# Key blocks of 128 for rows picked by matmul in a graph network, with the last keys of three table parts in one matmul

## The chip, the cores and the metric

The kernel runs on one core of a Trainium2 chip: five engines (TensorE for matmuls, VectorE, ScalarE, GpSimd, SyncE) with instruction streams of their own that meet at semaphores, an on-chip memory of 128 partitions, and a matmul accumulator (`PS`, eight banks). Times are microseconds (us) of the device for one execution. The time of a kernel is the median of its runs; the trace is of one more execution.

## What is computed

A graph of 3125 nodes and 103125 edges goes through two layers: an equivariant one (per-edge weights from a small network, messages, means over edges, batch norms, done twice), then two relational convolutions, each with a residual and a layer norm at the end of its layer. The part that matters here is the relational convolution, run once from 16 to 32 features and once from 32 to 16:

```python
def _rgcn_layer(x, src, dst, edge_type, W, root, bias):
    out = x @ root + bias
    x_src = x[src]
    for r in range(W.shape[0]):
        mask = (edge_type == r).astype(x.dtype)
        s = segment_sum(x_src * mask[:, None], dst, num_segments=x.shape[0])
        cnt = segment_sum(mask, dst, num_segments=x.shape[0])
        agg = s / jnp.clip(cnt, 1.0)[:, None]
        out = out + agg @ W[r]
    return out
...
x = _layernorm(x + _L0_gnn_ref(x, edge_attr_48, edge_attr_3, ...), axis=-1)
x = _layernorm(x + _L1_gnn_ref(x, edge_index, edge_type_8, W1, root1, b1, W2, root2, b2), axis=-1)
```

## The kernel before

Edges are laid out in 202 groups of 512 (4 tiles of 128). Four passes go over all groups, one for each sum over edges; passes 3 and 4 are the two relational convolutions, and the first two are not touched by the change.

In passes 3 and 4 a message is the row of the edge's source node, times the matrix of its relation, times a weight. Most groups get that product ready-made: a table `y1_d` (or `y2_d`) of every node times every relation's matrix is built ahead of the pass and stored, and GpSimd gathers its rows by index, four indirect DMAs for a group (line 419 in pass 3, line 461 in pass 4). The rest of the groups are **picked** instead, without a gather: VectorE compares the edges' source keys with the key numbers on the partitions (one-hots, `key_onehots3` and `key_onehots4`), TensorE multiplies the node table, cut into three bf16 parts, with these one-hots (`pick_rows3`, `pick_rows4`), VectorE masks the result by the block of nodes that the source lies in (`mask_picked3`, `mask_picked4`), TensorE multiplies with all relations' matrices (`relate3`, `relate4`) and VectorE selects the edge's relation (`select_relation`). In pass 3 the first group of every 8 is picked, 25 in all; in pass 4 three of every 10 (places 0, 3 and 7), 60 in all.

The node table of pass 3 holds 392 keys, in 4 blocks of 98; that of pass 4 holds 784 keys, in 7 blocks of 112. Each block needs one matmul for each of the three parts: 12 and 21 for a pick, each over 512 edges, all into one accumulator bank.

Every group then goes the same way. VectorE scales the gathered rows (`scale_rows`, line 1414) or selects the picked ones; the message is cut into three bf16 parts with casts on ScalarE and subtractions on VectorE; VectorE multiplies them into a stack of one-hots of the target's block (`stack3`, line 1455; `stack4`, line 1531), and writes one-hots of the target's place in its block (`low`); TensorE adds stack times one-hots into the sums (`scatter3`, line 641: 24 matmuls; `scatter4`, line 694: 12). In pass 4 ScalarE writes half of the `low` one-hots (line 973).

The order is written out by hand. `turn3` runs over 8 groups, `pair4` over 20. TensorE picks two to three picks ahead, between the scatters of other groups. GpSimd's gathers go into a ring of buffers, 4 groups deep in pass 3 and 7 in pass 4; a gather into a used buffer waits until VectorE has scaled the group that lay there. SyncE loads the keys of a pick, one row of 512 copied to as many partitions as a block has keys, as soon as the one-hots before are made (`load_keys`). The one-hot buffers of a pass are also four deep: `rests3` and `rests4` on VectorE and `masks4` on ScalarE wait for the scatter four groups back.

At the entrance of pass 3 VectorE makes the normalized rows `x1`, TensorE transposes them to `x1t`, multiplies them into the table `y1` (line 603; evacuated by VectorE and ScalarE and stored by SyncE) and with the root matrix (line 610). The picks' table is cut from `x1` itself, whose rows lie by key already: a cast on ScalarE (line 904), a subtraction on VectorE (1432), a cast (910), a subtraction (1436). At the entrance of pass 4 ScalarE makes `ht` from the sums (line 946); TensorE multiplies it into `y2` (line 676), then transposes it block by block for the picks' table (line 682).

## Time and profile before

| | us |
|---|---|
| median of 3 runs | 4136.02 |
| lowest and highest run | 4133.83, 4138.2 |
| the profiled execution | 4139.28 |
| its span, first to last instruction | 4137.2 |
| TensorE busy in the span | 3723.5 |
| VectorE busy | 3692.2 |
| ScalarE busy | 3154.2 |
| GpSimd busy | 2949.2 |

The profile gives, for each engine, when an instruction ran, on what tiles and from which line, what ended the idle time before it, and the clock that TensorE was granted. "issue" is time in which an engine waited for nothing that the profile shows. Busy time of TensorE is the time in which matmuls were under way, and they overlap, so that the duration of one is longer than the distance to the next. Passes 3 and 4 lie at some 2390 to 3345 us and 3345 to 4126 us of the span. A line number is that of the kernel before.

### The profile page before, as it was taken

How to read it: one execution, taken by the hardware profiler on the slowest of the kernel's cores; microseconds unless marked ns; L12 is line 12 of the kernel's file. 1: busy time of each engine (PE TensorE's matmuls, PEld its weight loads, DVE VectorE, ACT ScalarE, POOL GpSimd, SP SyncE). 2: the span in 40 equal slices, each digit the busy share in tenths (PEclk: the TensorE clock that was granted, in tenths of full speed). 3: DMA queues.
4: the chain of work that ended last, by engine and by line, in shares of the span. 5: the costliest groups of instructions: out<-in, count | busy, mean ns of one | idle time of the engine just before them, and what ended most of it. 6: DMA issues, size and time to landing. Idle time of an engine off the chain costs nothing.

```text
span 4137.2 us, 87821 instructions
## 1 busy us (share of the span) xinstructions
PE 3723.5 (90%) x22594; PEld 2275.4 (55%) x22594; DVE 3692.2 (89%) x10412; ACT 3154.2 (76%) x7709; POOL 2949.2 (71%) x2900
## 2 busy tenths in 40 slices
PE   7999999999997777777767789999999989999997
PEld 5777777777774333333333345555555545555554
DVE  8999999999998999999999877787778778888887
ACT  7999999999996898888888745455455557777776
POOL 6666666666663777777777567777777757777776
PEclk9999999999998889999999899999999999999999
DMA  3222222222221112111111111111111111111111
GB/s 70 46 45 45 46 44 45 46 45 45 45 44 38 37 41 41 39 41 40 41 40 40 33 50 19 19 19 17 19 19 19 16 37 27 25 26 26 25 25 16
DMA packets 219731, 144.96 MB, mean 35 GB/s; under 512 B 71049, under 2 KB 218927, under 8 KB 219537
## 3 DMA queue, kind: packets, MB, share of 16 engines
q0 software_dynamic: 92544, 37.95, 9.8%
q1 hardware_dynamic: 94688, 79.34, 7.0%
q10 hardware_dynamic: 32432, 26.95, 2.2%
q8 instruction: 21, 0.34, 0.0%
q14 instruction: 46, 0.37, 0.0%
HBM read 111.87 MB, written 32.12 MB: 35 GB/s over the span
## 4 chain that ended last, share of the span: by engine, by line
POOL 39%; PE 32%; issue 15%; DVE 10%; DMA 3%; ACT 1%; DVEq 0%; SPq 0%; ACTq 0%; POOLq 0%
POOL rows L419 28%; PE PS L477 20%; POOL rows L461 10%; PE PS L504 6%; DMA rows<-y_d,cidx_i 2%; PE PS L493 2%; PE PS L482 2%; DVE ysb L1445 1%; PE PS L641 1%; DVE prod L1403 1%; DVE prod L1178 1%; DVE ysb L1455 1%; DVE stk L1162 1%; DVE msg L1320 1%; DVE hids L1531 0%
## 5 line engine op out<-in xcount | busy, mean ns | idle before, releaser
L477 PE MATMUL PS<-low,stk 128*116 128x392 bf16 (+1 forms) x7272 | 1421.6, 345 | 271.8 <-DVE stk L1162 271.5
L477 PEld LDWEIGHTS PS<-low,stk 128*116 128x116 bf16 (+1 forms) x7272 | 819.9, 124 | 730.8 <-DVE stk L1162 373.9
L419 POOL DMA_INDIRECT rows<-in_x,ysb x808 | 847.3, 1049 | 407.5 <-DVE prod L1178 219.2
L419 POOL DMA_INDIRECT rows<-row_d,ysb x808 | 794.9, 984 | 299.5 <-issue 245.0
L419 POOL DMA_INDIRECT rows<-y_d,cidx_i x708 | 716.1, 1011 | 261.3 <-issue 209.1
L461 POOL DMA_INDIRECT rows<-y_d,cidx_i x568 | 587.9, 1035 | 200.8 <-issue 171.5
L1178 DVE TENSOR_TENSOR prod<-PS,rows 128x640 f32<-128x640 f32 x808 | 627.5, 819 | 23.5 <-PE PS L504 4.2
L1162 DVE TENSOR_TENSOR stk<-high,part 128x464 bf16<-128x464 bf16 (+1 forms) x1212 | 463.0, 410 | 0.2
L787 ACT ACTIVATE ldist<-k,s_lo 128x392 bf16<-128x392 f16 x808 | 436.1, 610 | 8.7 <-DVE ysb L1091 1.3
L641 PE MATMUL PS<-low,stk 128*128 128x392 bf16 x2448 | 421.4, 330 | 16.7 <-DVE stk L1455 16.5
L641 PE MATMUL PS<-ysb 128*128 128x392 bf16 x2400 | 412.1, 330 | 6.9 <-DVE ysb L1455 6.9
L781 ACT ACTIVATE ddist<-k,d_lo 128x196 bf16<-128x196 f16 x808 | 363.1, 449 | 0.0
L930 ACT ACTIVATE part<-rest 128x128 bf16<-128x128 f32 x202 | 62.6, 310 | 376.2 <-DVE rest L1136 376.2
L641 PEld LDWEIGHTS PS<-low,stk 128*128 128x128 bf16 x2448 | 237.9, 98 | 195.1 <-DVE stk L1455 28.6
L641 PEld LDWEIGHTS PS<-ysb 128*128 128x128 bf16 x2400 | 234.3, 98 | 176.3 <-DVE ysb L1455 11.2
L1148 DVE TENSOR_SCALAR low<-k,s_lo 128x784 bf16<-128x784 f16 x808 | 317.9, 415 | 0.0
L1320 DVE TENSOR_REDUCE msg<-prod 128x32 f32<-128x640 f32 x404 | 311.2, 813 | 0.0
L778 ACT ACTIVATE dist<-k,s_hi 128x116 bf16<-128x116 f16 x808 | 309.8, 383 | 0.0
L1194 DVE TENSOR_REDUCE msg<-prod 128x40 f32<-128x640 f32 x404 | 309.7, 806 | 0.0
L808 ACT ACTIVATE low<-ldist 128x1568 bf16<-128x1568 bf16 x202 | 302.0, 1495 | 0.1
L504 PE MATMUL PS<-w2b_s,hids 49*128 49x320 f32 x1616 | 280.8, 466 | 10.1 <-DVE prod L1178 10.1
L504 PE MATMUL PS<-w2a_s,hids 49*128 49x320 f32 x1616 | 275.4, 459 | 8.2 <-DVE prod L1178 8.2
(234 smaller groups left out, 6715.4 us busy)
## 6 DMA issues: line engine op xcount, KB each, us to landing
hid_d<-hids ACTq DMA_DIRECT2D x404, 64.0 KB
hids<-hid_d SPq DMA_DIRECT2D x202, 128.0 KB
attr<-in_attr SPq DMA_DIRECT2D x202, 112.0 KB
rows<-y_d,cidx_i POOLq DMA_INDIRECT x1276, 2.4
rows<-in_x,ysb POOLq DMA_INDIRECT x808
rows<-row_d,ysb POOLq DMA_INDIRECT x808
hi_r<-srow_d SPq DMA_DIRECT2D x85, 128.0 KB, 3.2
key_r<-srow_d SPq DMA_DIRECT2D x60, 112.0 KB, 2.8
```

The source lines that it names most:

```text
L419: eng.indirect_dma_start(rows[r][:, u * (width + room) + room:(u + 1) * (width + room)], None, table, bass.IndirectOffsetOnAxis(idx[:, g * ...
L461: eng.indirect_dma_start(rows4[r][:, u * NS:(u + 1) * NS], None, y2_d, bass.IndirectOffsetOnAxis(cidx_i[:, g * TILE_G + u:g * TILE_G + u + ...
L477: last = mm(PS[0:cols, ACC + half, 0:LO8], stk[b][:, part_, u * cols:(u + 1) * cols], low[b][:, u, half * LO8:(half + 1) * LO8], start=Fal ...
L504: last = mm(PS[:, WP + 2 * h + u, 0:NW1], t[at, h * P:(h + 1) * P], w2[at, :], start=True, stop=True)
L641: last = mm(PS[:, ACC + half, 0:LO8], stk3[m][:, part_, u * P:(u + 1) * P], low3[m][:, u, half * LO8:(half + 1) * LO8], start=False, stop= ...
L778: last = act(dist[:, u * cols:(u + 1) * cols], k16[:, kcol:kcol + cols], ACT.Abs, bias=hi[:, tile(g, u)], scale=-1.0)
L781: last = act(ddist[:, u, :], k16[:, K_IOTA:K_IOTA + LO16], ACT.Abs, bias=d_lo16[:, tile(g, u)], scale=-1.0)
L787: last = act(ldist[:, u, :], k16[:, K_IOTA:K_IOTA + LO8], ACT.Abs, bias=LOW[n][0][:, tile(g, u)], scale=-1.0)
L1148: v.tensor_scalar(low[b][:, u, 0:width], k16[:, K_IOTA:K_IOTA + width], lo[:, tile(g, u)], None, ALU.is_equal)
L1162: last = v.tensor_tensor(stk[b][:, m, 0:w * a].rearrange("p (t h f) -> p t h f", h=a, f=f), high[b][:, 0:w * a].rearrange("p (t h f) -> p ...
L1178: v.tensor_tensor(prod[:, h, :].rearrange("p (t j i) -> p t j i", t=2, j=nj), PS[:, WP + 2 * h:WP + 2 * h + 2, 0:NW1].rearrange("p t (j i) ...
L1320: last = v.tensor_reduce(mv[:, 2 * h:2 * h + 2, :], pv, AX, ALU.add)
```

## The change

The node tables of the picks are cut into blocks of 128 keys: 392 = 3 x 128 + 8 and 784 = 6 x 128 + 16. The full blocks are multiplied as before, three matmuls each. For the few keys that are left, the last 32 columns of the transposed rows are repeated into a new tile `ends`, which is transposed as the last block, so that the same 32 keys stand on partitions 0 to 31, 32 to 63 and 64 to 95. `tails` copies the second part of the table onto the second of these bands of the first part and the third part onto the third, and the key numbers of that block name a key in all three bands (keys that a full block already holds have none). One matmul over 96 partitions then adds the last keys of all three parts. A pick has 3 x 3 + 1 = 10 matmuls in pass 3 and 6 x 3 + 1 = 19 in pass 4.

The one-hots keep their number of instructions (4 and 7) and cover all 128 partitions, and so do the key loads. In pass 3 blocks of 128 no longer agree with the layout of `x1`, so the table is now made from four transposes of `x1t` and `ends`, behind the root matmuls. VectorE makes `ends` in pass 3, ScalarE in pass 4.

On TensorE, at the entrance of pass 3, from the root matmuls (the first row) to the end of the first pick (`sh` holds its one-hots, `s_hi` and `s_lo` the table's parts, `k` the identity); before:

```order
L610 MATMUL PS<-x1t,rr_s 128x392 x2
L620 MATMUL PS<-sh,s_hi 128x512
L620 MATMUL PS<-sh,s_lo 128x512
L620 MATMUL PS<-sh,s_hi 128x512 x2
L620 MATMUL PS<-sh,s_lo 128x512
L620 MATMUL PS<-sh,s_hi 128x512 x2
L620 MATMUL PS<-sh,s_lo 128x512
L620 MATMUL PS<-sh,s_hi 128x512 x2
L620 MATMUL PS<-sh,s_lo 128x512
L620 MATMUL PS<-sh,s_hi 128x512
```

and now:

```order
L612 MATMUL PS<-x1t,rr_s 128x392 x2
L618 MATMUL PS<-k,x1t 128x128 x3
L618 MATMUL PS<-k,ends 128x128
L628 MATMUL PS<-sh,s_hi 128x512
L628 MATMUL PS<-sh,s_lo 128x512
L628 MATMUL PS<-sh,s_hi 128x512 x2
L628 MATMUL PS<-sh,s_lo 128x512
L628 MATMUL PS<-sh,s_hi 128x512 x2
L628 MATMUL PS<-sh,s_lo 128x512
L628 MATMUL PS<-sh,s_hi 128x512
L630 MATMUL PS<-sh,s_hi 128x512
```

Four transposes stand between the root matmuls and the first pick, and the pick ends with a single matmul from another line (630).

On VectorE at the same place, from the copy of `x1t` to the first masked pick; before:

```order
L1425 COPY x1t<-PS 128x392
L1430 COPY ysb<-PS 98x512 x8
L1432 TENSOR_TENSOR prod<-x,s_hi 98x512
L1367 TENSOR_SCALAR sh<-key_r,k 98x512 x4
L1436 TENSOR_TENSOR s_hi<-prod,s_lo 98x512
L1383 SCALAR_TENSOR_TENSOR picked<-hi_r,k,PS 128x512
```

and now:

```order
L1439 COPY x1t<-PS 128x392
L1444 COPY ysb<-PS 98x512 x8
L1445 COPY ends<-x1t 128x128
L1381 TENSOR_SCALAR sh<-key_r,k 128x512 x4
L1455 TENSOR_TENSOR prod<-PS,s_hi 128x512
L1457 TENSOR_TENSOR s_hi<-prod,s_lo 128x512
L1452 COPY s_hi<-s_lo 32x128
L1452 COPY s_hi<-s_hi 32x128
L1397 SCALAR_TENSOR_TENSOR picked<-hi_r,k,PS 128x512
```

The copy into `ends` and the first one-hots come ahead of the two subtractions, which read the transposes in `PS`, and the two copies of the tails stand behind them.

On TensorE inside the loop of pass 4, the end of a pick and what follows (a scatter in one row, then the product with the relations' matrices); before:

```order
L704 MATMUL PS<-sh,s_hi 128x512 x2
L704 MATMUL PS<-sh,s_lo 128x512
L704 MATMUL PS<-sh,s_hi 128x512 x2
L704 MATMUL PS<-sh,s_lo 128x512
L704 MATMUL PS<-sh,s_hi 128x512 x2
L704 MATMUL PS<-sh,s_lo 128x512
L704 MATMUL PS<-sh,s_hi 128x512
L691 REGISTER_ALU
L694 MATMUL PS<-low,stk 128x392 x12
L714 MATMUL PS<-rw2c,ysb 128x128 x4
```

and now:

```order
L714 MATMUL PS<-sh,s_lo 128x512
L714 MATMUL PS<-sh,s_hi 128x512 x2
L714 MATMUL PS<-sh,s_lo 128x512
L714 MATMUL PS<-sh,s_hi 128x512 x2
L714 MATMUL PS<-sh,s_lo 128x512
L714 MATMUL PS<-sh,s_hi 128x512
L715 MATMUL PS<-sh,s_hi 128x512
L701 REGISTER_ALU
L704 MATMUL PS<-low,stk 128x392 x12
L725 MATMUL PS<-rw2c,ysb 128x128 x4
```

The last two of the three matmuls over the seventh block are gone, and nothing has moved around them; every pick of both passes ends like this. GpSimd's instructions are the same ones in the same order.

The diff, cut:

```diff
-KEYS = 112
+BLOCKS, BLOCKS3, TAIL = LO4 // P + 1, LO8 // P + 1, 32
...
-        tab_rest = prod[0:KEYS, :, :].rearrange("p a n -> p (a n)")[:, 0:LO4 // KEYS * P]
-        tab = [t[0:KEYS, 0:LO4 // KEYS * P // 2].bitcast(bf16).rearrange("p (c n) -> p c n", n=P)
+        tab_rest = prod[:, :, :].rearrange("p a n -> p (a n)")[:, 0:BLOCKS * P]
+        tab = [t[:, 0:BLOCKS * P // 2].bitcast(bf16).rearrange("p (c n) -> p c n", n=P)
...
-        tab3 = [t[0:CH, 0:C8 * P // 2].bitcast(bf16).rearrange("p (c n) -> p c n", n=P) for t in (s_hi8, s_lo8, s_hi4)]
-        tab3_rest = prod[0:CH, :, :].rearrange("p a n -> p (a n)")[:, 0:C8 * P]
+        tab3 = [t[:, 0:BLOCKS3 * P // 2].bitcast(bf16).rearrange("p (c n) -> p c n", n=P) for t in (s_hi8, s_lo8, s_hi4)]
+        tab3_rest = prod[:, :, :].rearrange("p a n -> p (a n)")[:, 0:BLOCKS3 * P]
+        ends = sb("ends", [P, P])
...
-        key_r, hi_r = sb("key_r", [KEYS, GROUP], f16), sb("hi_r", [P, GROUP], f16)
-        key_oh = sh[0:KEYS, :, :].rearrange("p t c -> p (t c)")[:, 0:BLOCKS * GROUP // 2].bitcast(bf16)\
+        key_r, hi_r = sb("key_r", [P, GROUP], f16), sb("hi_r", [P, GROUP], f16)
+        key_oh = sh[:, :, :].rearrange("p t c -> p (t c)")[:, 0:BLOCKS * GROUP // 2].bitcast(bf16)\
...
-        key_oh3 = key_oh[0:CH, 0:C8, :]
+        key_oh3 = key_oh[:, 0:BLOCKS3, :]
...
-        key_oh4 = [key_oh, ysb[0:KEYS, 0:BLOCKS * GROUP // 2].bitcast(bf16).rearrange("p (c e) -> p c e", c=BLOCKS)]
+        key_oh4 = [key_oh, ysb[:, 0:BLOCKS * GROUP // 2].bitcast(bf16).rearrange("p (c e) -> p c e", c=BLOCKS)]
...
-                rows_, line = (CH, srow3_d) if m == 0 else (KEYS, srow4_d)
-                eng.dma_start(key_r[0:rows_, :], line[0:1, at].broadcast_to([rows_, GROUP])).then_inc(s_key[m], 16)
+                line = srow3_d if m == 0 else srow4_d
+                eng.dma_start(key_r[:, :], line[0:1, at].broadcast_to([P, GROUP])).then_inc(s_key[m], 16)
...
             def load_blocks(m, t):
...
+            eng.wait_ge(s_ends, 1)
+            for c in range(BLOCKS3):
+                of = x1t[:, c * P:(c + 1) * P] if c < BLOCKS3 - 1 else ends[:, :]
+                last = nc.tensor.transpose(PS[:, 7, c * P:(c + 1) * P], of, k(Q_ID, P))
+            last.then_inc(s_ttr3, 1)
...
             def pick_rows3(t, blocks):
...
                 for c in blocks:
-                    for q in range(3):
-                        last = mm(PS[:, 6, :], tab3[q][:, c, :], key_oh3[:, c, :], start=c == 0 and q == 0,
-                                  stop=c == C8 - 1 and q == 2)
-                if blocks[-1] == C8 - 1:
+                    if c < BLOCKS3 - 1:
+                        for q in range(3):
+                            mm(PS[:, 6, :], tab3[q][:, c, :], key_oh3[:, c, :], start=c == 0 and q == 0, stop=False)
+                    else:
+                        last = mm(PS[:, 6, :], tab3[0][0:3 * TAIL, c, :], key_oh3[0:3 * TAIL, c, :], start=False, stop=True)
+                if blocks[-1] == BLOCKS3 - 1:
                     last.then_inc(s_pick[0], 1)
...
-            eng.wait_ge(s_tleft3, 2)
+            eng.wait_ge(s_tleft3, 3)
...
-            pick_rows3(0, range(C8))
+            pick_rows3(0, range(BLOCKS3))
...
-            pick_rows3(1, range(C8))
+            pick_rows3(1, range(BLOCKS3))
...
+            eng.wait_ge(s_ends, 2)
             for c in range(BLOCKS):
-                last = nc.tensor.transpose(PS[0:KEYS, c // 4, (c % 4) * P:(c % 4 + 1) * P], ht[:, c * KEYS:(c + 1) * KEYS],
-                                           k(Q_ID, P))
+                of = ht[:, c * P:(c + 1) * P] if c < BLOCKS - 1 else ends[:, :]
+                last = nc.tensor.transpose(PS[:, c // 4, (c % 4) * P:(c % 4 + 1) * P], of, k(Q_ID, P))
...
-                for c in range(BLOCKS):
+                for c in range(BLOCKS - 1):
...
-                        last = mm(PS[:, 6 + b, :], tab[q][:, c, :], key_oh4[b][:, c, :], start=c == 0 and q == 0,
-                                  stop=c == BLOCKS - 1 and q == 2)
+                        mm(PS[:, 6 + b, :], tab[q][:, c, :], key_oh4[b][:, c, :], start=c == 0 and q == 0, stop=False)
+                last = mm(PS[:, 6 + b, :], tab[0][0:3 * TAIL, BLOCKS - 1, :], key_oh4[b][0:3 * TAIL, BLOCKS - 1, :],
+                          start=False, stop=True)
...
-            eng.wait_ge(s_node, NODE_X1)
-            act(tab3[0].rearrange("p c n -> p (c n)"), x1[:, :, :].rearrange("p c n -> p (c n)"), ACT.Copy).then_inc(s_tcut3, 1)
...
                 act(y1v[:, n, :], PS[0:CH, pair_of(n), :], ACT.Copy).then_inc(s_yact, 1)
...
+            eng.wait_ge(s_ttr3, 1)
+            act(tab3[0].rearrange("p c n -> p (c n)"), PS[:, 7, :], ACT.Copy).then_inc(s_tcut3, 1)
             eng.wait_ge(s_tleft3, 1)
...
             last.then_inc(s_act, 1)
+            eng.wait_ge(s_act, ACT_H)
+            act(ends[:, :].rearrange("p (q n) -> p q n", q=P // TAIL),
+                ht[:, LO4 - TAIL:LO4].unsqueeze(1).broadcast_to([P, P // TAIL, TAIL]), ACT.Copy).then_inc(s_ends, 1)
...
-                for c in range(C8):
-                    last = v.tensor_scalar(key_oh3[:, c, :], key_r[0:CH, :], k(Q_KEY8 + c, 1, CH), None, ALU.is_equal)
+                for c in range(BLOCKS3):
+                    last = v.tensor_scalar(key_oh3[:, c, :], key_r[:, :], k(Q_KEY8 + c, 1), None, ALU.is_equal)
...
+            v.tensor_copy(ends[:, :].rearrange("p (q n) -> p q n", q=P // TAIL),
+                          x1t[:, LO8 - TAIL:LO8].unsqueeze(1).broadcast_to([P, P // TAIL, TAIL])).then_inc(s_ends, 1)
+            key_onehots3(0)
...
+            def tails(table, block):
+                for q in (1, 2):
+                    at = slice(q * TAIL, (q + 1) * TAIL)
+                    last = v.tensor_copy(table[0][at, block, :], table[q][at, block, :])
+                return last
             eng.wait_ge(s_tcut3, 1)
-            v.tensor_tensor(tab3_rest, x1[:, :, :].rearrange("p c n -> p (c n)"),
-                            tab3[0].rearrange("p c n -> p (c n)"), ALU.subtract).then_inc(s_tleft3, 1)
-            key_onehots3(0)
+            v.tensor_tensor(tab3_rest, PS[:, 7, :], tab3[0].rearrange("p c n -> p (c n)"), ALU.subtract).then_inc(s_tleft3, 1)
             eng.wait_ge(s_tcut3, 2)
...
+            eng.wait_ge(s_tleft3, 2)
+            tails(tab3, BLOCKS3 - 1).then_inc(s_tleft3, 1)
...
-            v.tensor_tensor(tab_rest, PS[0:KEYS, 0:2, :].rearrange("p a n -> p (a n)")[:, 0:BLOCKS * P],
+            v.tensor_tensor(tab_rest, PS[:, 0:2, :].rearrange("p a n -> p (a n)")[:, 0:BLOCKS * P],
...
+            eng.wait_ge(s_tleft, 2)
+            tails(tab, BLOCKS - 1).then_inc(s_tleft, 1)
...
-    for c in range(LO4 // KEYS):
-        c32[:, Q_KEY4 + c] = np.arange(P) + c * KEYS
-    c32[:, Q_HI4] = np.arange(P) // HID
-    for c in range(C8):
-        c32[:, Q_KEY8 + c] = np.arange(P) + c * CH
-    c32[:, Q_HI8] = np.arange(P) // NS
+    row = np.arange(P)
+    tail = np.where((row < 3 * TAIL) & (row % TAIL >= TAIL - LO4 % P), LO4 - TAIL + row % TAIL, -1)
+    tail3 = np.where((row < 3 * TAIL) & (row % TAIL >= TAIL - LO8 % P), LO8 - TAIL + row % TAIL, -1)
+    for c in range(BLOCKS):
+        c32[:, Q_KEY4 + c] = row + c * P if c < BLOCKS - 1 else tail
+    c32[:, Q_HI4] = row // HID
+    for c in range(BLOCKS3):
+        c32[:, Q_KEY8 + c] = row + c * P if c < BLOCKS3 - 1 else tail3
+    c32[:, Q_HI8] = row // NS
```

## Rows read from the trace of the kernel before

**Rows 1.** The page's part 4: chain that ended last, shares by engine:

```profile
POOL 39%; PE 32%; issue 15%; DVE 10%; DMA 3%; ACT 1%; DVEq 0%; SPq 0%; ACTq 0%; POOLq 0%
```

**Rows 2.** Stages: window, us, busy us (instructions) of each engine, PEclk, DMA, GB/s:

```profile
2440.00:3320.00 880.00, 862.99 (x5038) 505.54 (x5037) 700.06 (x2071) 443.55 (x1337) 676.24 (x669) 1.00 0.11 19
...
3425.00:4110.00 685.00, 655.00 (x3740) 372.37 (x3738) 593.14 (x1991) 498.72 (x1098) 529.28 (x512) 1.00 0.15 25
```

**Rows 3.** Groups of pass 3: busy us, mean ns, idle before with releaser:

```profile
L419 POOL DMA_INDIRECT rows<-y_d,cidx_i x669 | 676.9, 1012 | 203.9 <-issue 197.5 <-DVE msg L1414 6.4
...
L930 ACT ACTIVATE part<-rest 128x128 bf16<-128x128 f32 x191 | 59.2, 310 | 351.6 <-DVE rest L1136 351.6
...
L1367 DVE TENSOR_SCALAR sh<-key_r,k 98x512 bf16<-98x512 f16 x88 | 26.4, 363 | 0.0
```

**Rows 4.** Groups of pass 4, the same view:

```profile
L461 POOL DMA_INDIRECT rows<-y_d,cidx_i x512 | 530.0, 1035 | 156.0 <-issue 153.3 <-DVE msg L1414 2.7
...
L1375 DVE TENSOR_SCALAR sh<-key_r,k 112x512 bf16<-112x512 f16 x182 | 55.2, 373 | 0.0
```

**Rows 5.** Waits of pass 4: total us, times, longest us:

```profile
DVE msg L1414 <- DMA rows<-y_d,cidx_i: 26.6, 13, 2.7
```

**Rows 6.** Timeline, pass 3 entrance: start us, us, instruction, [idle before, releaser]:

```profile
2388.60 1.58 PE L610 MATMUL PS<-x1t,rr_s 128*128 128x392 f32 x4 [1.29 <-DVE ysb L1430]
...
2389.18 0.63 ACT L910 ACTIVATE s_lo<-prod 98x512 bf16<-98x512 f32 x1 [1.17 <-DVE prod L1432]
...
2390.11 0.69 DVE L1436 TENSOR_TENSOR s_hi<-prod,s_lo 98x512 bf16<-98x512 f32 x1
...
2390.85 0.39 PE L620 MATMUL PS<-sh,s_hi 98*128 98x512 bf16 x1 [0.67 <-DVE s_hi L1436]
...
2391.73 0.38 PE L620 MATMUL PS<-sh,s_lo 98*128 98x512 bf16 x1
...
2398.55 0.94 POOL L419 DMA_INDIRECT rows<-y_d,cidx_i  x1 [45.86 <-DMA y_d<-ysb]
...
2406.74 0.28 DVE L1414 TENSOR_TENSOR msg<-rows,we 128x128 f32<-128x128 f32 x1
...
2419.59 0.94 POOL L419 DMA_INDIRECT rows<-y_d,cidx_i  x1 [0.30 <-issue]
```

**Rows 7.** Timeline, end of pass 3 and entrance of pass 4:

```profile
3326.45 9.81 PE L641 MATMUL PS<-ysb 128*128 128x392 bf16 x48 [2.91 <-DVE ysb L1455]
...
3336.10 8.12 PE L641 MATMUL PS<-low,stk 128*128 128x392 bf16 x48
...
3346.64 2.06 ACT L952 ACTIVATE ysb<-PS 98x512 f32<-98x512 f32 x4 [1.31 <-PE PS L676]
...
3356.03 2.06 DVE L1375 TENSOR_SCALAR ysb<-key_r,k 112x512 bf16<-112x512 f16 x7 [1.68 <-DMA y_d<-ysb]
...
3356.74 0.98 POOL L461 DMA_INDIRECT rows<-y_d,cidx_i  x1 [26.59 <-DMA y_d<-ysb]
```

**Rows 8.** Timeline inside pass 4: TensorE, then ScalarE:

```profile
3549.88 2.16 PE L694 MATMUL PS<-low,hids 128*128 128x392 bf16 x12 [2.60 <-DVE hids L1531]
...
3654.42 2.15 PE L694 MATMUL PS<-low,hids 128*128 128x392 bf16 x12
...
3658.78 0.84 ACT L973 ACTIVATE low<-ldist 128x784 bf16<-128x784 bf16 x1
```

**Rows 9.** Timeline inside pass 4: two gathers on GpSimd:

```profile
3519.93 0.94 POOL L461 DMA_INDIRECT rows<-y_d,cidx_i  x1 [0.30 <-issue]
...
3521.18 1.90 POOL L461 DMA_INDIRECT rows<-y_d,cidx_i  x1 [0.30 <-issue]
```

**Rows 10.** The chain in order of time, pass 3: one landing each turn:

```profile
2691.30 2.44 DMA rows<-y_d,cidx_i
...
2728.78 2.39 DMA rows<-y_d,cidx_i
...
2765.30 2.40 DMA rows<-y_d,cidx_i
```

13 lines of the change are left out of this document (7 added, 6 removed).

## Prediction

> **What bounds the kernel now.** I read the chain's shares first: GpSimd leads with 39%, TensorE has 32% [rows 1]. That is a mean over four passes, and the change lies in the last two only, so the stages come next. In pass 3 TensorE is busy 862.99 of 880 us (98%) and in pass 4 655.00 of 685 (96%), GpSimd only 676.24 and 529.28 (77% in each) [rows 2]. By busy time alone TensorE is the bound, and that reading is wrong. The groups by line say what GpSimd does between its gathers: in pass 3 it is busy 676.9 us and idle 203.9, of which 197.5 is "issue", the step from one indirect DMA to the next, and 6.4 is put down to VectorE [rows 3]. 676.9 + 203.9 is 880.8: the whole window, with 669 gathers at 880 / 669 = 1.315 us each. In pass 4 it is 530.0 + 153.3 + 2.7 = 686.0 of 685, at 1.338 us each [rows 4]. So GpSimd issues gathers back to back through both passes. The proof that 1.315 is its own pace stands at the entrance of pass 3: from 2398.55 to 2419.59 it issues 16 gathers, a full ring of buffers that nobody has to release, and needs 21.04 / 16 = 1.315 us for each [rows 6]. VectorE on its side waits for landed rows (26.6 us in pass 4) [rows 5]. TensorE sits behind VectorE, which sits behind GpSimd.
>
> **The picks.** A pick in pass 3 goes from 12 matmuls to 10, and there are 25; one in pass 4 goes from 21 to 19, and there are 60. From the first matmul of a pick at 2390.85 to the one at 2391.73 lie four, so one is 0.88 / 4 = 0.22 us [rows 6]. Removed: 25 x 2 x 0.22 = 11.0 us and 60 x 2 x 0.22 = 26.4 us, 37.4 us of TensorE. The last matmul of a pick contracts 96 rows and the others 128, before 98 or 112; its 512 columns stay, and I price it at the same 0.22. On the path that sets the end the 37.4 us are worth 0: a group's gather is neither earlier nor shorter because TensorE waits longer for VectorE. What is late next is what was late before, the gather.
>
> **One-hots on VectorE.** Their number stays (4 for a pick of pass 3, 7 for one of pass 4); they cover 128 partitions, before 98 and 112. The form on 98 partitions took 363 ns in the mean, the one on 112 took 373 [rows 3, 4]: 14% more partitions for 3% more time, columns alike. Bounds for 128: no cost, or in proportion to the partitions, 4 x 0.363 x 30 / 98 = 0.44 us for each of 25 picks and 7 x 0.373 x 16 / 112 = 0.37 for each of 60, 33.5 us in all, part of it into waits for rows. The two rows lie far nearer to no cost, and I take 0.
>
> **Key loads.** SyncE's loads of the keys carry 128 copies of a 1 KB row for 98 or 112; each is issued as soon as the one-hots before are done, one or more picks ahead of its use. 0.
>
> **Entrance of pass 3.** The first table part was cast from the normalized rows beside TensorE's transposes of them; now it waits for four new transposes behind the root matmuls, which end at 2388.60 + 1.58 = 2390.18. Four transposes are bounded by those same 1.58; then come a cast (0.63), a subtraction (0.69), a cast and a subtraction, and two copies of 32 partitions, each at most another 0.69: ready at 2390.18 + 1.58 + 2.64 + 1.38 = 2395.78 at most; with transposes and copies at nothing, 2392.82. Before, the first pick began at 2390.85 [rows 6]. So it is 2.0 to 4.9 us later, less four matmuls (0.9) over the two first picks. Queued behind the picks are the products, the first group's selection on VectorE, and with it the scaling of the first gathered group, at 2406.74. That scaling frees the buffer for the 17th gather at 2419.59, 12.8 us later [rows 6]. At most 4.0 of these 12.8 us are used: 0 on the path. Without that cover it would be 4 us, once. The start of the gathers, at 2398.55, hangs on the stored y1 table; on that path ScalarE only loses a cast.
>
> **Entrance of pass 4.** ScalarE gets one copy of 128x128 between making h and the first evacuation of y2, which feeds the table that the gathers wait for. It stands idle there for 1.31 us before 3346.64 [rows 7], and its cast of 128x128 takes 0.310 [rows 3]: hidden, with some 1.0 us to spare; without the gap, 0.3 us. VectorE's two copies of the tails stand ahead of its one-hots at 3356.03, before which it waits 1.68 us for the stored table [rows 7]; at 0.69 each they fit. The gathers start with that table at 3356.74 [rows 7], where they were.
>
> **The sum.** 0 on the path from all parts. The profiled execution took 4139.28 us (span 4137.2 and 2.1 around it), 3.3 above the median of 4136.02; from the median I forecast **4136.0**.
>
> **Rival 1: TensorE was the bound after all.** For it speaks its 98% in pass 3. Then all 37.4 us come off: 4098.6. Against it speaks GpSimd's pace, the same with no buffer to wait for as in the steady state. 5%.
>
> **Rival 2: TensorE's longer idle costs it its clock (slower).** In pass 4 it idles 2.60 us at one place of each 20 groups, and the 12 matmuls behind take 2.16 us, the fast rate [rows 8]; the granted clock of the stage is 1.00 [rows 2]. After an idle of 2.91 us at the end of pass 3, 48 matmuls took 9.81 us against 8.12 for the 48 behind them [rows 7]: 1.7 us lost to a stretch at 1.2 GHz. The change widens the idle of 2.60 by up to 6 x 0.44 = 2.6 us. If each of the 10 stretches of 20 groups lost 1.7 us and handed it on, that is 17 us: 4153. The first to notice would be ScalarE, which writes one-hots into a buffer that the scatter four groups earlier must have left: the tightest place is a scatter ending at 3654.42 + 2.15 = 3656.57 and the write at 3658.78 [rows 8], 2.2 us of room. It decides from there on; a drop of 1.7, less the 1.3 us that three lighter picks on the way give back, stays below. 5%. The Trainium skill, "TensorE: Matmul & The Clock Gate", section "What's actually happening", has throttling as the default that activity lifts, so it expects a drop once the idle widens. By that rule alone the time would be the rival's 4153, and the trace agrees with it only in the idle of 2.91 us.
>
> **Rival 3: the gathers meet VectorE at other moments.** Of two gathers of the same shape one took 0.94 us and the next, issued with the same gap, 1.90 [rows 9]. So the pace depends on what runs beside it. In pass 3 a turn of 8 groups takes 28 x 1.315 = 36.8 us in the mean, but 37.48 from 2691.30 to 2728.78 and 36.52 to 2765.30 [rows 10]. All 25 turns short would be 25 x 0.3 = 7.8 us less, all long 25 x 0.66 = 16 more (4152), and a long one is followed by a short one here. VectorE's work in a turn isn't reordered and waits on landed rows, which ties its moments to the gathers; that speaks against a large shift. 5% for more than 8 us slower, 2% for more than 8 us faster. The Trainium skill, "SBUF — State Buffer", section "Who interferes with whom", says that VectorE and GpSimd share one pair of ports, held as a lock. It would make the 1.90 us a gather locked out by VectorE's burst; it moves no number here.
>
> **How the numbers follow.** A measurement of this kernel can tell about 0.2%, 8.3 us, from no change. Forecast 81% (with small misses of either sign), rival 1 5%, rival 2 5%, rival 3 7%, and 1% for each sign of what I haven't seen. So faster 5 + 2 + 1 = 8%, slower 5 + 5 + 1 = 11%, same 81%. Range: down, all turns short (7.8) and the spread of the runs (2.2): 4126; up, half of all turns long (8.2), the spread, and the 0.3 of pass 4's entrance: 4147. Rivals 1 and 2 stay outside, 10% together.
>
> **What the next profile would show.** Right: the gathers of both passes still follow each other with an idle of some 0.30 us and means near 1.01 and 1.03; they start within 1 us of 2398.6 and 3356.7; TensorE is busy about 11 us less in pass 3 and 26 in pass 4, and waits that much more for VectorE's stacks. Wrong: gathers that wait on VectorE by more than the issue step, a one-hot on 128 partitions well over 0.37 us, a first gather of pass 4 that starts late, VectorE or ScalarE waiting for TensorE inside the loops, or a shorter mean gather.

## The result, and the profile after

The changed kernel took 4105.65 us (median of 6 runs, 4096.99 to 4106.75) against 4135.35 for the kernel before beside it (6 runs): a ratio of 0.9923, 95% interval 0.9912 to 0.9933, so some 30 us faster. The forecast was 4136.0 with 4126 as the lower end of its range, and only 8% on faster: it was wrong.

The profiled execution took 4096.99 us, 8.7 under its own median, so its span (4094.9) shows more than the change brought. By stretches, each read from the times of the gathers, before and after: the first gather of pass 3 starts at 2398.55 and 2392.90 (the two passes ahead of it are the same); pass 3's gathers take 931.6 and 927.5 us from the first start to the last end; from there to pass 4's first gather 26.6 and 22.8; **pass 4's gathers 762.1 and 732.9**; then 18.4 and 18.8 to the end. One stretch holds 29.2 us, near the 29.7 between the medians.

The stages of the changed kernel (window, its length, busy us and instructions of TensorE, weight loads, VectorE, ScalarE, GpSimd, then TensorE's granted clock, DMA share, GB/s):

```profile
2440.00:3300.00 860.00, 841.08 (x4902) 493.57 (x4925) 688.45 (x2041) 436.85 (x1317) 659.51 (x659) 1.00 0.14 20
...
3425.00:4070.00 645.00, 618.26 (x3505) 352.26 (x3554) 580.03 (x1949) 487.24 (x1073) 492.63 (x501) 1.00 0.19 27
```

The groups of pass 4 in the second of these windows (busy us, mean ns of one, idle before):

```profile
L463 POOL DMA_INDIRECT rows<-y_d,cidx_i x501 | 493.8, 986 | 152.7 <-issue 152.1 <-DVE msg L1428 0.6
...
L1389 DVE TENSOR_SCALAR ysb<-key_r,k 128x512 bf16<-128x512 f16 x182 | 54.5, 368 | 0.0
L1389 DVE TENSOR_SCALAR sh<-key_r,k 128x512 bf16<-128x512 f16 x175 | 53.3, 374 | 0.0
```

GpSimd still issues back to back: 152.1 us of "issue" for 501 gathers is 0.30 each, as before. What changed is the gather itself: 986 ns in the mean where it took 1035 [rows 4]. Of the 568 gathers of pass 4, 29 took over 1.8 us before; after, none. Summed over 0.94 us each, the gathers' excess was 54.0 us and is 24.8.

The clearest view is one place where the gathers of both kernels start at the same distance from VectorE's work, to the 0.01 us shown. VectorE of the kernel before (start us, us; the gathers beside it are [rows 9]):

```profile
3518.86 2.13 DVE L1375 TENSOR_SCALAR ysb<-key_r,k 112x512 bf16<-112x512 f16 x7
3520.91 1.07 DVE L1531 TENSOR_TENSOR stk<-high,part 128x512 bf16<-128x512 bf16 x3
3521.91 0.21 DVE L1414 TENSOR_TENSOR msg<-rows,we 128x64 f32<-128x64 f32 x1
3522.05 0.21 DVE L1136 TENSOR_TENSOR rest<-msg,part 128x64 f32<-128x64 f32 x1
```

VectorE of the changed kernel at such a place, 55.22 us later:

```profile
3574.08 2.14 DVE L1389 TENSOR_SCALAR ysb<-key_r,k 128x512 bf16<-128x512 f16 x7
3576.14 1.08 DVE L1556 TENSOR_TENSOR stk<-high,part 128x512 bf16<-128x512 bf16 x3
3577.14 0.21 DVE L1428 TENSOR_TENSOR msg<-rows,we 128x64 f32<-128x64 f32 x1
3577.28 0.21 DVE L1150 TENSOR_TENSOR rest<-msg,part 128x64 f32<-128x64 f32 x1
```

and GpSimd of the changed kernel beside it:

```profile
3575.16 0.94 POOL L463 DMA_INDIRECT rows<-y_d,cidx_i  x1 [0.31 <-issue]
3576.40 0.96 POOL L463 DMA_INDIRECT rows<-y_d,cidx_i  x1 [0.30 <-issue]
3577.67 0.95 POOL L463 DMA_INDIRECT rows<-y_d,cidx_i  x1 [0.30 <-issue]
```

VectorE does the same work in the same time, and a gather that starts 0.19 us behind the end of the seven one-hots takes 0.96 us where it took 1.90. The gather of 1.90 ends at 3523.08; taking off the usual 0.94, it got going at 3522.14, when the three stack multiplications and the scaling behind them (ended 3522.12) were over. All 29 end like this: their end less 0.94 lies 0.01 to 0.02 us behind the end of the scaling. So I read them as held until VectorE's multiplications were over; where in its run a held gather stands still, the trace does not show. The one visible difference on VectorE is the number of partitions in the one-hots ahead.

### The profile page after: what moved, and what is told of

Same layout as the page of the kernel before. It is cut to its first block, busy times and chain, and to the rows that moved or that the text cites. A ratio compares the mean times of both kernels' runs of the same rounds, so it can differ in the third digit from the quotient of the medians.

```text
span 4094.9 us, 87412 instructions
## 1 busy us (share of the span) xinstructions
PE 3671.8 (90%) x22345; PEld 2253.2 (55%) x22428; DVE 3692.1 (90%) x10417; ACT 3152.4 (77%) x7710; POOL 2911.6 (71%) x2900
## 4 chain that ended last, share of the span: by engine, by line
POOL 43%; PE 32%; issue 15%; DVE 7%; DMA 2%; DVEq 0%; ACT 0%; SPq 0%; POOLq 0%; ACTq 0%
POOL rows L421 30%; PE PS L479 20%; POOL rows L463 14%; PE PS L506 6%; PE PS L495 2%; PE PS L484 2%; PE PS L650 1%; DMA rows<-y_d,cidx_i 1%; DVE prod L1192 1%; DVE ysb L1468 1%; DVE stk L1176 1%; DVE msg L1334 1%; DVE ysb L1478 0%; DVE prod L1417 0%; DMA y_d<-ysb 0%
## 5 line engine op out<-in xcount | busy, mean ns | idle before, releaser
L421 POOL DMA_INDIRECT rows<-y_d,cidx_i x708 | 712.0, 1006 | 261.3 <-issue 211.8
L463 POOL DMA_INDIRECT rows<-y_d,cidx_i x568 | 558.7, 984 | 197.0 <-issue 173.0
L650 PE MATMUL PS<-low,stk 128*128 128x392 bf16 x2448 | 420.7, 330 | 22.4 <-DVE stk L1478 22.2
```

The costliest lines, as they stand in the source:

```text
L421: eng.indirect_dma_start(rows[r][:, u * (width + room) + room:(u + 1) * (width + room)], None, table, bass.IndirectOffsetOnAxis(idx[:, g * ...
L463: eng.indirect_dma_start(rows4[r][:, u * NS:(u + 1) * NS], None, y2_d, bass.IndirectOffsetOnAxis(cidx_i[:, g * TILE_G + u:g * TILE_G + u + ...
L650: last = mm(PS[:, ACC + half, 0:LO8], stk3[m][:, part_, u * P:(u + 1) * P], low3[m][:, u, half * LO8:(half + 1) * LO8], start=False, stop= ...
```

## The experiments

The table gives all runs: the ratio to the kernel before measured on the same chip, the stretch of pass 4's 568 gathers from the first start to the last end, and how many of them took over 1.8 us, the latter two from each run's own trace.

| run | ratio, 95% interval | pass 4, us | over 1.8 us |
|---|---|---|---|
| before | | 762.1 | 29 |
| changed | 0.9923, 0.9912 to 0.9933 | 732.9 | 0 |
| e1_load128 | 1.0000, 0.9990 to 1.0009 | 762.2 | 28 |
| e2_load112_pass3 | 0.9999, 0.9989 to 1.0009 | 762.2 | 29 |
| e3_load_112_16 | 0.9930, 0.9914 to 0.9947 | 734.0 | 0 |
| e4_21_matmuls | 0.9936, 0.9919 to 0.9952 | 733.6 | 0 |
| e6_ends_tile | 1.0000, 0.9990 to 1.0010 | 761.0 | 28 |
| e7_onehots128 | 0.9932, 0.9915 to 0.9949 | 732.8 | 0 |
| e8_ends_last | 0.9928, 0.9911 to 0.9944 | 733.1 | 0 |
| e9_onehots112 | 0.9997, 0.9987 to 1.0007 | 761.9 | 29 |
| e10_last128 | 1.0048, 1.0031 to 1.0064 | 779.5 | 19 |
| e11_first6_128 | 1.0002, 0.9992 to 1.0012 | 762.9 | 28 |
| e12_onehots96 | 1.0035, 1.0021 to 1.0050 | 775.6 | 7 |
| e13_onehots120 | 0.9937, 0.9920 to 0.9954 | 732.9 | 0 |
| f1_onehots113 | 0.9931, 0.9915 to 0.9948 | 733.4 | 0 |
| f2_onehots97 | 0.9998, 0.9988 to 1.0007 | 761.4 | 28 |
| f3_gaps4 | 1.0039, 1.0026 to 1.0051 | 757.0 | 0 |
| f4_gaps3 | 0.9968, 0.9955 to 0.9980 | 732.5 | 0 |
| g1_gap_behind_first | 0.9968, 0.9956 to 0.9981 | 748.2 | 5 |
| g2_onehots_upper64 | 1.0098, 1.0081 to 1.0115 | 780.0 | 0 |

### Loads and matmuls

In the trace of before the long gathers follow SyncE's key loads as closely as they follow the one-hots, so the loads were tried first, together with the matmuls.

Kernel before, key row of pass 4 copied to 128 partitions; pass 3's to 112:

```diff
-                rows_, line = (CH, srow3_d) if m == 0 else (KEYS, srow4_d)
+                rows_, line = (CH, srow3_d) if m == 0 else (P, srow4_d)        # e1
+                rows_, line = (KEYS, srow3_d) if m == 0 else (KEYS, srow4_d)   # e2
```

> The kernel before, with one edit: SyncE's key loads of pass 4 fill 128 partitions in place of 112 (the one-hots still read 112, the matmuls stay at 21). Theory L (the load): a load to 112 partitions holds back the gather that GpSimd issues beside it, because in the trace of before a gather that starts 0.02, 0.49 or 0.75 us after such a load always ends 1.91 to 1.92 us after it, and in the trace of after one at the same places ends by itself (0.96 to 1.17 us long, 0.94 at the last). By L this edit alone brings the whole gain of pass 4: about 4135 - 29 = 4106 us, and no gather of 1.9 us left. Theory M (the matmuls): the freed time of TensorE moved the moments at which gathers meet VectorE; then nothing changes, 4135 us, and the gathers of 1.9 us stay. Theory V (VectorE's one-hots on 128 partitions): 4135 us as well.

> The kernel before, with one edit: the key loads of pass 3 fill 112 partitions in place of 98 (nothing reads the other 14). Theory L: each of 25 loads now holds back a gather to 1.92 us after it; in the trace of before the next gather starts 0.48 us after such a load and takes 0.94 to 0.99, so it would take 1.43: up to 25 x 0.45 = 11 us slower, some 4142 to 4147 us, with gathers of 1.4 us at that place. If 112 partitions are harmless by themselves and it takes what runs in pass 4: 4135 us. Theories M and V: 4135 us.

Changed kernel, the load of pass 4 in two pieces of 112 and 16 partitions, and, apart from that, two matmuls of zeros more in each pick:

```diff
+                for rows_ in ((slice(0, P),) if m == 0 else (slice(0, 112), slice(112, P))):     # e3
...
+                for q in range(2):                                                                 # e4
+                    mm(PS[:, 6 + b, :], zeros[:, 0:P], key_oh4[b][:, q, :], start=False, stop=False)
```

> The changed kernel, with one edit: each key load of pass 4 is issued as two, to partitions 0 to 111 and 112 to 127. Theory L: the held-back gathers return, near 4135 us, a little more if the second load holds back too. Theories M and V: 4105 us, since the matmuls and one-hots stay those of the changed kernel.

> The changed kernel, with one edit: each pick gets two matmuls of zeros of the same shape, so that a pick has 12 and 21 again. Theory L: TensorE's time counts for nothing and it stays at 4105 us, within 0.2%. Theory M: the gain goes, 4135 us. Theory V: 4105 us.

Neither end moves: the wider load leaves the 1.9 us gathers (28), the split load leaves none, and with 12 and 21 matmuls again the changed kernel keeps its gain (0.9936). GpSimd's group in pass 4 with the wider load, then in the changed kernel with 21 matmuls:

```profile
L461 POOL DMA_INDIRECT rows<-y_d,cidx_i x481 | 499.6, 1039 | 146.6 <-issue 146.3 <-DVE msg L1414 0.3
```

```profile
L463 POOL DMA_INDIRECT rows<-y_d,cidx_i x500 | 493.7, 987 | 152.4 <-issue 147.9 <-DVE msg L1432 4.6
```

So the loads are not the cause, and the matmuls that the change is named for are worth nothing that the runs can tell: the 0.13% between 0.9923 and 0.9936 lies inside the intervals.

### Addresses or one-hots

Two differences were left: the new tile `ends` moves the tiles behind it by 512 bytes, and the one-hots of pass 4 cover 128 partitions. Each was done alone, and each taken back alone. (Where the expectation of e7 has "21... 12", a pick of pass 4 has 21 matmuls; the 12 is a slip.)

```diff
+        ends = sb("ends", [P, P])                    # e6: before, unused tile at the same place
...
-                    last = v.tensor_scalar(key_oh4[b][:, c, :], key_r[0:KEYS, :], k(Q_KEY4 + c, 1, KEYS), None, ALU.is_equal)
+                    last = v.tensor_scalar(key_oh4[b][:, c, :], key_r[:, :], k(Q_KEY4 + c, 1), None, ALU.is_equal)   # e7: before
```

> The kernel before with one tile more, of 512 bytes per partition, that nothing uses, laid where the change lays its tile for the last keys: every later tile (messages, low parts, key row, heads, results) stands 512 bytes further on; every instruction is as before. Theory A (the addresses of the tiles alone): pass 4's gathers lose their 1.9 us cases, excess over 0.94 us falls from 54 to about 25 us, and the time falls by about 29 us, ratio near 0.993. Theory V (the one-hots' 128 partitions): no change, ratio 1.000, excess 54.

> The kernel before with the key row loaded to 128 partitions and the one-hots of pass 4 built on 128 partitions, while the 21... 12 matmuls of a pick still read 112 of them; no tile moves. Theory V (the one-hots' 128 partitions): about 29 us faster, ratio near 0.993, excess of pass 4's gathers about 25 us. Theory A (addresses alone): no change, ratio 1.000, excess 54. The prediction's upper bound for the longer one-hots, 33.5 us slower, would show here by itself.

```diff
-        ends = sb("ends", [P, P])                    # e8: changed, the tile laid behind all others
+        ends = sb("ends", [P, P])
...
-                    last = v.tensor_scalar(key_oh4[b][:, c, :], key_r[:, :], k(Q_KEY4 + c, 1), None, ALU.is_equal)   # e9: changed
+                    last = v.tensor_scalar(key_oh4[b][0:112, c, :], key_r[0:112, :], k(Q_KEY4 + c, 1, 112), None, ALU.is_equal)
```

> The changed kernel with its new tile laid behind all the others, so that every other tile stands where it does in the kernel before; every instruction is as in the changed kernel. Theory A: the gain goes, ratio about 1.000, excess in pass 4 about 54 us. Theory V: stays fast, ratio near 0.993, excess about 25 us.

> The changed kernel with pass 4's one-hots built on 112 partitions, and the matmuls of the full blocks over 112: the keys on partitions 112 to 127 of each full block are left out of the picks. Addresses and loads as in the changed kernel. Theory V: the gain goes, ratio about 1.000, excess about 54 us. Theory A: stays fast, ratio near 0.993, excess about 25 us.

All four agree. The wider one-hots alone, in the kernel before with its 21 matmuls, give 0.9932; the changed kernel without them gives 0.9997. GpSimd's group and the one-hots in pass 4, first of the kernel before with wide one-hots:

```profile
L461 POOL DMA_INDIRECT rows<-y_d,cidx_i x501 | 493.6, 985 | 152.7 <-issue 147.8 <-DVE msg L1414 4.9
...
L1375 DVE TENSOR_SCALAR sh<-key_r,k 128x512 bf16<-128x512 f16 x182 | 55.5, 374 | 0.0
L1375 DVE TENSOR_SCALAR ysb<-key_r,k 128x512 bf16<-128x512 f16 x182 | 54.4, 367 | 0.0
```

then GpSimd's of the changed kernel with narrow ones:

```profile
L463 POOL DMA_INDIRECT rows<-y_d,cidx_i x482 | 499.2, 1036 | 146.9 <-issue 146.3 <-DVE msg L1428 0.6
```

The one-hots themselves take the same time on 128 partitions (374 and 367 ns) as on 112 (373 in [rows 4]). The gain is that seven operations of VectorE cover 16 partitions more, and it is paid out on GpSimd.

### What in the width decides

Four runs on the kernel before. In all of them only the width of pass 4's one-hots changes (with the key row loaded to 128 partitions where they need it, which e1 showed to be worth nothing):

```diff
+                    w_ = P if c == BLOCKS - 1 else KEYS      # e10; e11: P if c < BLOCKS - 1 else KEYS; e12: 96; e13: 120
-                    last = v.tensor_scalar(key_oh4[b][:, c, :], key_r[0:KEYS, :], k(Q_KEY4 + c, 1, KEYS), None, ALU.is_equal)
+                    last = v.tensor_scalar(key_oh4[b][0:w_, c, :], key_r[0:w_, :], k(Q_KEY4 + c, 1, w_), None, ALU.is_equal)
```

> The kernel before (key row loaded to 128 partitions, which by itself changes nothing) with only the last of a group's seven one-hots in pass 4 built on 128 partitions, the other six on 112. Theory last (what VectorE did just before the gather starts decides): the whole gain, about 30 us, ratio near 0.993, excess of pass 4's gathers about 25 us. Theory all (each of the seven has its part): about a seventh, some 4 us, ratio near 0.999. Theory any (one operation on 112 in the burst is enough to hold the gather): no change.

> The reverse: the first six of seven one-hots of pass 4 on 128 partitions, the last on 112. Theory last: no change, ratio 1.000, excess 54 us. Theory all: about 25 us faster, ratio 0.994. Theory any: no change.

> The kernel before with pass 4's one-hots on 96 partitions and its picking matmuls over 96: the keys on partitions 96 to 111 of each block are left out of the picks. Theory whole (only an operation on all 128 partitions frees the gathers): no change, ratio 1.000, excess 54 us. Theory quarters (a multiple of 32 partitions does): about 30 us faster, ratio 0.993, excess 25 us.

> The kernel before with pass 4's one-hots on 120 partitions (key row loaded to 128; matmuls over 112 as before). Theory whole: no change, ratio 1.000, excess 54 us. If the effect grows with the number of partitions, about half the gain, ratio near 0.9965, excess about 40 us.

None of my theories foresaw the set. 120 partitions do all that 128 do. 96 are worse than 112. Six wide one-hots with a narrow last one are the kernel before to 0.02%, and six narrow ones with a wide last one are 0.48% slower than it: there, gathers that start together with the last one-hot, which take 0.94 us in the kernel before, are held too. VectorE, then GpSimd, of the kernel with only the last one-hot wide (the view merges the shapes of a run of seven):

```profile
3510.42 1.08 DVE L1532 TENSOR_TENSOR stk<-high,part 128x512 bf16<-128x512 bf16 x3
3511.43 0.21 DVE L1415 TENSOR_TENSOR msg<-rows,we 128x64 f32<-128x64 f32 x1
```

```profile
3508.92 0.94 POOL L461 DMA_INDIRECT rows<-y_d,cidx_i  x1 [0.30 <-issue]
3510.17 2.42 POOL L461 DMA_INDIRECT rows<-y_d,cidx_i  x1 [0.30 <-issue]
```

2.42 less 0.94 puts the true start of the second at 3511.65, when the stacks and the scaling behind them were over (3511.64), the same place as in the kernel before; it only waited longer for it. What the last one-hot covers, and what the six ahead of it cover, both count.

The 96 partitions are not more of the same as 112. The gathers that start 0.73 us behind the start of the last one-hot, which the kernel before holds, take 0.94 to 0.97 us in that run (15 of them). Others are held: 36 that start with the last one-hot take 1.48, and 7 that start 0.2 to 0.3 us ahead of it take 2.69, where the kernel before has 0.94 to 0.95 at both places. GpSimd, then VectorE, of the run with 96:

```profile
3443.16 1.48 POOL L461 DMA_INDIRECT rows<-y_d,cidx_i  x1 [0.31 <-issue]
```

```profile
3443.41 1.08 DVE L1532 TENSOR_TENSOR stk<-high,part 128x512 bf16<-128x512 bf16 x3
```

1.48 less 0.94 puts the true start at 3443.70, in the midst of the three multiplications and not behind them.

Since 120 did as 128, and 112 and 96 are whole multiples of 16, the next pair stepped over those two multiples by one partition: 113 and 97.

```diff
+                    w_ = 113      # f1; f2: 97, picks over 96
```

> The kernel before (key row loaded to 128 partitions, matmuls over 112) with pass 4's one-hots on 113 partitions. Theory sixteens (what counts is whether the operation reaches into the last of eight blocks of 16 partitions; 112 is seven blocks, 96 is six): the whole gain, ratio near 0.993, gathers of pass 4 over 733 us, excess 25 us. If the effect grows with the number of partitions: as the kernel before, 762 us. Theory chance (each count sets its own pattern): any of the levels seen, 733, 762, 777 us.

> The kernel before with pass 4's one-hots on 97 partitions and the picking matmuls over 96: the keys on partitions 96 to 111 of each block are left out of the picks. Theory sixteens: 97 reaches into the seventh block as 112 does, so the time of the kernel before, ratio 1.000, gathers over 762 us, and not the 775.6 us of 96 partitions. If the effect goes by the number of partitions, or chance: about 775 us, ratio 1.0035.

Both steps are there. 113 partitions give the full gain (733.4 us, no gather over 1.8), 97 give the time of 112 (761.4 against 775.6 for 96). GpSimd's group in pass 4 on 113 partitions, then on 97:

```profile
L461 POOL DMA_INDIRECT rows<-y_d,cidx_i x500 | 493.2, 986 | 152.4 <-issue 151.8 <-DVE msg L1415 0.6
```

```profile
L461 POOL DMA_INDIRECT rows<-y_d,cidx_i x482 | 500.1, 1038 | 146.9 <-issue 146.6 <-DVE msg L1415 0.3
```

For one-hots that start at partition 0, the stretch goes by how many sixteens of partitions they reach into: eight (113, 120, 128) gives 733 us, seven (97, 112) 762, six (96) 776. Which gathers are held is another matter, as the run with 96 shows.

The last run of this kind asked whether the last sixteen or their number decides: one-hots on partitions 64 to 127 only, with picks over 64 to 111.

```diff
+                    last = v.tensor_scalar(key_oh4[b][64:P, c, :], key_r[64:P, :], k(Q_KEY4 + c, 1)[64:P, :], None, ALU.is_equal)
```

> The kernel before (key row loaded to 128 partitions) with pass 4's one-hots built on the upper 64 partitions only, 64 to 127: four sixteens, the last one among them; the picking matmuls read partitions 64 to 111, so the keys on partitions 0 to 63 of each block are left out of the picks. Theory last sixteen (the operation has to reach the last sixteen partitions): the whole gain, gathers of pass 4 over 733 us, ratio 0.993. Theory count (all eight sixteens must be touched, fewer are worse): 762 us or more, ratio 1.000 or above, as 96 partitions gave 775.6 us.

Its time (780.0 us in pass 4, ratio 1.0098) agrees with "count", its gathers with "last sixteen": none is over 1.8 us, and their mean is 992 ns. The time was lost elsewhere. The window of that run, and waits of it in pass 4 (engine, line, what it waited for: total us, times, longest), behind its group of gathers:

```profile
L461 POOL DMA_INDIRECT rows<-y_d,cidx_i x468 | 464.3, 992 | 181.6 <-issue 130.0 <-DVE msg L1414 51.6
```

```profile
3425.00:4070.00 645.00, 645.00 (x3397) 340.85 (x3396) 543.82 (x1804) 451.76 (x985) 463.61 (x468) 0.93 0.18 26
```

```profile
ACT low L973 <- PE PS L694: 59.7, 41, 3.1
PEld PS L694 <- issue: 58.4, 230, 0.8
POOL rows L461 <- DVE msg L1414: 51.6, 42, 2.3
```

TensorE never stands idle there: it is busy all 645.00 us, at a granted clock of 0.93, a mean over 2.4 GHz and, for a part, 1.2. In the same window of the kernel before it is busy 623.36 us at 1.00. ScalarE waits for TensorE, and GpSimd waits 51.6 us for buffers. So this run is bound by TensorE, and its time can't decide between the two theories; why the clock fell is open. With the gathers at other moments than in the other runs, their short times point to the last sixteen and do not prove it.

### A pause on VectorE

If a gather gets in only where VectorE pauses, a pause should free it with the narrow one-hots as well. In f3 VectorE waits for its own first and second stack multiplication in every group of pass 4 (kernel before); f4 does the same in pass 3 of the changed kernel.

```diff
                         parts(3, m % 2, q).unsqueeze(2).broadcast_to([P, TILE_G, 8, NS]), ALU.mult)
+                    if q < 2:
+                        last.then_inc(s_gap[1], 1)
+                        eng.wait_ge(s_gap[1], 2 * g + q + 1)
```

> The kernel before with VectorE waiting for its own result behind the first and the second of the three stack multiplications of each group in pass 4. Theory burst (a gather gets in only where VectorE pauses): the gathers that start 0.74 us after the last one-hot's start take about 1.0 to 1.2 us in place of 1.90, the excess of pass 4 falls from 54 to 25 us or less, time 20 to 30 us less, ratio near 0.994. Theory state (the one-hots before leave something that holds the gather until the later small operations): the 1.9 us gathers stay, ratio 1.000 or a little above, as VectorE has some 0.2 us a group more.

> The changed kernel with the same two waits of VectorE for itself among the three stack multiplications of each group in pass 3, where gathers start 0.08 us late on average. Theory burst: excess of pass 3's gathers falls from about 47 to under 20 us and the time by about 30 us against the changed kernel, ratio to the kernel before near 0.986. Theory state: excess stays, ratio 0.993.

In f3 the gathers are freed: none over 1.8 us, and an excess of 24.8 us as in the changed kernel. At such a place as shown above, VectorE and then GpSimd:

```profile
3653.32 1.32 DVE L1532 TENSOR_TENSOR stk<-high,part 128x512 bf16<-128x512 bf16 x3
```

```profile
3653.59 0.96 POOL L462 DMA_INDIRECT rows<-y_d,cidx_i  x1 [0.30 <-issue]
```

The three multiplications take 1.32 us in place of 1.07, and the gather 0.96 in place of 1.90. But the time rose by 0.39%. Two waits of f3 in pass 4 point to why, and f4 has the second one too, also in pass 4, which its edit does not touch:

```profile
POOL rows L462 <- DVE msg L1415: 27.9, 20, 2.9
...
DVE rest L1137 <- issue: 19.1, 7, 2.9
```

```profile
DVE rest L1151 <- issue: 22.2, 7, 3.3
```

Seven times in 645 us, VectorE stands still for some 3 us with nothing that it waits for. The queue that carries instructions moved 80 packets in both, where it moved 46 before (transfers, MB, share; before, then f3):

```profile
q14 instruction: 46, 0.37, 0.0%
```

```profile
q14 instruction: 80, 0.66, 0.1%
```

So with VectorE's longer program more code is loaded while it runs, and I read the stalls as waits for that code, which no run tries by itself. They eat much of what the gathers gained; the 41.0 and 40.1 us from the last gather to the end (18.4 before) I read as the work left over. In pass 3 the waits freed nothing: f4's excess there is 51.1 us, and 46.0 to 52.6 in the others. There the theory of the burst fell.

g1 has one wait only, behind the first multiplication, in the groups whose stack follows one-hots (6 of 20):

```diff
+                    if q == 0 and t is not None:
+                        last.then_inc(s_gap[1], 1)
+                        eng.wait_ge(s_gap[1], t)
```

> The kernel before with VectorE waiting for its own result once, behind the first of the three stack multiplications, and only in the groups of pass 4 whose stack follows the one-hots (one wait in three groups, in place of the two in each group that put VectorE 20 us behind). Theory burst: the 1.90 us gathers fall to about 0.96, the excess of pass 4 from 54 to about 30 us or less, the time by 20 to 29 us, ratio 0.993 to 0.995. Theory state, or a pause that costs VectorE what the gathers win: ratio 1.000 or above.

No more code is loaded than before (45 packets), and it is 13.8 us faster than before on the same chip (0.9968). The gathers that start 0.73 to 0.74 us behind the start of the last one-hot, 29 of which took 1.89 to 1.90 us before, are 38 here and all take 0.95 to 0.96; what remains (excess 40.0 us against 24.8) lies with other gathers. VectorE at one of these places, then GpSimd, then the group of pass 4:

```profile
3612.34 1.20 DVE L1532 TENSOR_TENSOR hids<-high,part 128x512 bf16<-128x512 bf16 x3
```

```profile
3612.61 0.96 POOL L462 DMA_INDIRECT rows<-y_d,cidx_i  x1 [0.30 <-issue]
```

```profile
L462 POOL DMA_INDIRECT rows<-y_d,cidx_i x490 | 495.7, 1012 | 149.4 <-issue 144.5 <-DVE msg L1415 4.9
```

The size was under the 20 to 29 us expected, the main sign came: with a wait of 0.13 us on VectorE at the right place the gather is not held. How the wait does it stays open. Between the first and the second multiplication VectorE stands idle from 3612.75 to 3612.78, the gather started at 3612.61 and lost 0.02 us, and with the wide one-hots it needs no such pause.

## Why the prediction was wrong, point by point

**What bounds the kernel: right.** GpSimd's gathers run back to back in both passes, before and after, with 0.30 us between them. The profile after supports it: the change of the gathers went into the time in full (29.2 us of gathers, 29.7 of the medians).

**The picks: right.** 37.4 us less of TensorE are worth nothing on the path; e4 puts the matmuls back and keeps the gain. TensorE's busy share of the stages hardly moved: 98% and 96% before [rows 2], 841.08 of 860 and 618.26 of 645 after, since pass 4 got shorter with it. For each gather it is busy 1.276 us in pass 3 where it was 1.290, and 1.234 in pass 4 where it was 1.279: some 10 us over 708 gathers and 26 over 568, the 11 and 26 that were forecast. A busy 98% was no bound; rival 1 came near the size of the gain, for a wrong reason.

**The one-hots: the step that failed.** The prediction asked what seven operations on 128 partitions cost VectorE, gave 0 to 33.5 us slower, and took 0. Their own cost is 0, as taken (373 and 374 ns). It never asked what they do to the engine beside them, and excluded a gain without a reason. The measured worth of this term is 28 us to the good (e7: 0.9932 of 4137.5), all of it on GpSimd.

**Rival 3: the right place, the wrong size.** It had read the two gathers of [rows 9] and named a gather locked out by VectorE's burst. Then it priced itself from pass 3, whose turns differ by little, gave a gain over 8 us 2%, and held that a large shift was unlikely because VectorE's moments are tied to the gathers. The runs showed that no moment had to shift: at the same phase the gather is held or not. Pricing from pass 4 was at hand: 29 gathers of some 1.90 there, at 0.95 over the usual 0.94, are 27.6 us, the gain that came. The Trainium skill, "SBUF — State Buffer", section "Who interferes with whom", says that VectorE's multiplication of two tensors in on-chip memory takes the read side of the shared ports, against GpSimd instructions that read there, and infers that it does not stall the making of a DMA's descriptors. The trace agrees with the first where the gather, which reads its row numbers there (`cidx_i`), takes 1.90 us beside three such multiplications, and not where it takes 0.96 beside the same three; the inference no run tries apart from that reading. The prediction took the held gathers as given ("it moves no number here"); their number was what moved. One slip besides: 25 x 0.3 is 7.5 us, not 7.8.

**Rival 2: did not happen.** The granted clock is 1.00 in both windows after, as before.

**Key loads, addresses: right at 0.** e1, e2, e3, e6 and e8 move the time by nothing that the runs can tell.

**The entrances: nearly right.** The first pick of pass 3 starts 3.9 us behind the end of the root matmuls where it was 0.7: 3.2 us later, inside the 2.0 to 4.9 of the prediction, and the 17th gather still follows with 0.30 us. Pass 4's first gather follows pass 3's last after 22.8 to 24.4 us in the six kernels with the new tables, and 23.8 to 26.6 in the fourteen others, which have the old ones: in the mean 23.3 and 25.2, so some 2 us sooner where 0 was said. Their cause was not tried. The start of pass 3's gathers varies from 2392.9 to 2402.5 over all kernels; the 5.7 us of the first profile are no effect of the change.

**Pass 3.** Its one-hots went from 98 to 128 partitions, seven to eight sixteens, and its gathers' excess stayed within what the runs show among themselves: 50.6 us before and 46.5 after, 46.0 to 52.6 over all runs with the old ones, 46.5 to 51.9 over those with the new. The gain is pass 4's alone.

**The signs named.** "A shorter mean gather" stood among the signs of a wrong forecast, and it is the one that appeared, in pass 4: 986 ns.

**Still open.** The step at whole sixteens is shown on both sides of 112 and of 96, and so are gathers that end as if held until VectorE's multiplications were over, and that a wait among these frees. How the partitions of the one-hots, which in the kernel before end ahead of the held gather, decide on it is not. Neither is it known why a wide last one-hot behind six narrow ones is worse than seven narrow ones, why 96 partitions hold other gathers than 112, nor why the gathers of pass 3 don't react.

**What ends last now.** Waits in pass 4 of the changed kernel:

```profile
POOL rows L463 <- issue: 152.1, 499, 0.3
...
PE PS L704 <- DVE stk L1556: 12.0, 11, 1.7
PE PS L704 <- DVE hids L1556: 12.0, 11, 1.4
POOL rows L463 <- DVE msg L1428: 0.6, 2, 0.3
```

The gathers still lead, with 0.04 us over their shortest in the mean. VectorE's wait for landed rows (26.6 us [rows 5]) is gone from the list: with 580.03 of 645 us busy it keeps pace with little to spare, and f3 shows that 0.25 us more in each group plus its stalls is already too much. No version here beats the changed kernel.

## What to carry to other kernels

Where one engine's instructions follow each other without a wait for anybody, their mean duration is the price of everything: list its longest ones, find what the neighbour engine does beside them, and price a change there by their number and excess, even if the edit seems to be about another engine. An operation that costs its own engine nothing can cost or save on another, so a bound "no cost to so much slower" needs a reason before it leaves out the gain. And when a gain comes from nowhere, take each difference alone and back alone: four runs here left one line of the diff.
